# A routed feed-forward layer with diagonal attention: scatter by halves into per-expert regions, dense work reordered beside it, expert loop written out

**Profile.** The page is one execution under the profiler, slowest core; times in us unless marked ns, Lnnn a source line. Parts: engine busy times, 40 slices in busy tenths (PEclk is TensorE's granted clock), DMA queues, the critical chain, the costliest instruction groups (busy, mean ns, idle before and its releaser), DMA issues.

```text
span 375.4 us, 5484 instructions
## 1 busy us (share of the span) xinstructions
PE 238.0 (63%) x1323; PEld 182.4 (49%) x1325; DVE 185.0 (49%) x518; ACT 111.8 (30%) x329; POOL 150.1 (40%) x170
## 2 busy tenths in 40 slices
PE   0699766311111046956999998898878898998100
PEld 0597356211000042632737887677767676786100
DVE  6988844010100048895546555454544545545176
ACT  1333493000000001430332554443444445444000
POOL 6330177777777400000000355455545464455400
PEclk9999989555555558995999999999999999999755
DMA  7997934211111100030000122322222222221199
GB/s 234 319 300 197 352 105 159 73 59 60 55 55 63 39 0 0 0 94 0 2 0 0 38 82 78 82 83 67 74 74 66 75 78 78 74 66 35 43 335 331
DMA packets 35446, 36.86 MB, mean 98 GB/s; under 512 B 5523, under 2 KB 30611, under 8 KB 35075
## 3 DMA queue, kind: packets, MB, share of 16 engines
q1 hardware_dynamic: 28550, 24.67, 22.7%
q0 software_dynamic: 4576, 9.91, 7.9%
q10 hardware_dynamic: 2304, 2.10, 1.6%
HBM read 18.79 MB, written 17.86 MB: 98 GB/s over the span
## 4 chain that ended last, share of the span: by engine, by line
PE 48%; another core or an unknown queue 19%; DVE 15%; issue 6%; ACT 4%; DMA 4%; SPq 2%; POOLq 0%; POOL 0%; DVEq 0%; ACTq 0%
PE PS L899 10%; PE PS L918 10%; PE PS L795 4%; PE PS L796 4%; PE PS L908 3%; PE PS L775 3%; PE PS L816 3%; PE PS L909 3%; PE PS L896 3%; DMA xnT<-ydram 2%; PE PS L892 2%; SPq L324 2%; PE PS L783 2%; DVE st L407 1%
## 5 line engine op out<-in xcount | busy, mean ns | idle before, releaser
L394 POOL DMA_INDIRECT ydram<-fw x79 | 75.6, 957 | 150.9 <-DVE fw L639 130.1
L386 POOL DMA_INDIRECT xslot<-XR,idx x64 | 62.1, 971 | 39.8 <-DVE idx L515 20.6
L918 PE MATMUL PS<-fw 89*128 (+1 forms) x316 | 51.4, 285 | 9.3 <-ACT fw L748 5.7
L783 PE MATMUL PS<-mbd,xnT 128*128 128x128 f32 x64 | 15.1, 369 | 55.3 <-issue 36.1
L918 PEld LDWEIGHTS PS<-fw 89*128 89x128 f32 (+1 forms) x316 | 41.3, 190 | 15.0 <-issue 13.5
L702 ACT ACTIVATE sS<-PS,sbc 128x512 f32<-128x512 f32 (+1 forms) x18 | 12.2, 685 | 116.8 <-PE PS L796 116.8
L631 DVE TENSOR_TENSOR prod<-prod,PS 128x176 f32<-128x176 f32 x79 | 26.6, 337 | 40.7 <-ACT prod L743 23.9
L557 DVE TENSOR_TENSOR prod<-PS,XR 128x512 f32<-128x512 f32 x8 | 5.5, 690 | 75.9 <-remote 71.9
L783 PEld LDWEIGHTS PS<-mbd,xnT 128*128 128x128 f32 x64 | 13.2, 279 | 59.0 <-issue 41.5
L639 DVE TENSOR_SCALAR fw<-PS,fw 128x128 f32<-128x128 f32 x79 | 27.5, 349 | 26.4 <-remote 13.0
L743 ACT ACTIVATE prod<-PS 128x176 f32<-128x176 f32 x79 | 25.0, 316 | 40.1 <-PE PS L899 33.7
(11 more groups left out here) (123 smaller groups left out, 388.6 us busy)
## 6 DMA issues: line engine op xcount, KB each, us to landing
fw<-xslot SPq DMA_DIRECT2D x79, 72.0 KB
xslot<-fw SPq DMA_DIRECT2D x6, 864.0 KB, 9.8
fw<-in_w SPq DMA_DIRECT2D x1, 2816.0 KB, 10.4
X<-in_x SPq DMA_DIRECT2D x4, 512.0 KB, 6.2
XR<-ydram SPq DMA_DIRECT2D x8, 256.0 KB, 4.5
out<-X ACTq DMA_DIRECT2D x16, 128.0 KB, 5.7
xnT<-ydram SPq DMA_DIRECT2D x8, 256.0 KB, 7.8
fw<-in_w SPq DMA_DIRECT2D x1, 1536.0 KB
```

The source lines that it names most:

```text
L386: pool.indirect_dma_start(xslot, bass.IndirectOffsetOnAxis(ap=idx[:, k, t:t + 1], axis=0), XR[:, t, :], None).then_inc(d_sc[k][h], 16)
L394: pool.indirect_dma_start(ydram, bass.IndirectOffsetOnAxis(ap=RX[:, v, P:P + 1].bitcast(I32), axis=0), yb[:, v, :], None).then_inc(d_y[v], 16)
L783: ins = pe.matmul(PS[:, 6 + g % 2, t * P:(t + 1) * P], xnT[:, tile * P:(tile + 1) * P], mbd[:], start=True, stop=True)
L918: ins = pe.matmul(PS[:, 6 + b, 0:P], raT[0:n, b, k * P:(k + 1) * P], w2[0:n, bass.ds(e * 2 * P + k * P, P)], start=(k == 0), stop=(k == 1))
```

**Timings so far.**

| | before |
|---|---|
| median of 3 | 378.11 us (377.54 to 378.95) |
| profiled execution | 377.19 us, span 375.4 us |
| PE busy | 238.0 us, 63% |
| DVE busy | 185.0 us, 49% |
| ACT busy | 111.8 us, 30% |
| POOL busy | 150.1 us, 40% |
| DMA | 36.86 MB, mean 98 GB/s |

**Computes.**

```python
# x: 16 x 256 tokens of 128 features; 16 experts, top 2, 176 hidden; shared part 352 hidden
def attn(x):                       # 16 heads of 8; the score of a token is with itself only
    q, k, v = heads(x) @ Wq.T, heads(x) @ Wk.T, heads(x) @ Wv.T
    probs = softmax((q * k).sum(-1) / sqrt(128), axis=0)      # over the 16 chunks
    return probs[..., None] * v.sum(axis=1)[:, None]
def ffn(x):
    scores = softmax(x @ gate_w + gate_b); top_vals, top_idx = top_k(scores, 2)
    cw = (one_hot(top_idx) * top_vals[..., None]).sum(1)
    a = silu(x @ w1[e] + b1[e]) * (x @ w3[e] + b3[e])          # every expert e
    y = sum_e(cw[e] * (a @ w2[e] + b2[e]))
    z = (silu(x @ sw1 + sb1) * (x @ sw3 + sb3)) @ sw2 + sb2    # shared experts
    return y + z
xn = layernorm(x)
out = x + attn(xn) + ffn(xn)
```

**Patch.**

- Each expert has a region of its own in `xslot`, 33 slots of 128 rows, so a row number needs no count of other experts' tokens. Ranks are computed by halves (16 tiles each), and the scatters of a half wait for that half's indices alone.
- The pads are written after the counts are known, one slot of 128 rows behind the last row of each expert, at an address from a register; the 15 spare slots are written at the start. Each row load reads its slot number into a register.
- Between the scatters GpSimd waits at given points until `up`, `project`, `fold` or `down` have come to a given number.
- `fold` is new: a matmul that subtracts the first row of w13 from the others and writes 127 rows; row 127 of the weights holds the bias, and a column of ones in front of the token features meets it. The bf16 bias matmul is gone. ScalarE and VectorE split the folded weights from PSUM, in 11 parts.
- The dense part is written out in an order that mixes `up`, `down`, `project`, `fold`, scores and attention; its counted loop is gone.
- The expert loop is written out for all 79 slots on TensorE, ScalarE, VectorE and GpSimd (SyncE keeps a counted loop). The tail takes its loads and stores in pairs, but for the last two.

```diff
-FZ = UN
-NF = (NS + FZ - 1) // FZ
+TOK, CWT = P + 1, P + 2
+RS = N // P + 1
+ND = NS - 2 * N // P
+NSL = NE * RS + ND
+NZ = NE + ND
+TAIL = tuple((c, 2) for c in range(0, C - 2, 2)) + ((C - 2, 1), (C - 1, 1))
-NW = 8
+NW = 11
+KEPT = 4
+RAW = 8
+WP = P - 1
+PACE_UP = {8: 3, 11: 4, 12: 5, 14: 6, 16: 7, 31: 11, 33: 12, 38: 13, 40: 14, 48: 16, 50: 17, 58: 19, 60: 20}
+PACE_Y = {18: 1, 19: 2, 22: 3, 23: 4, 27: 5, 29: 6, 32: 7, 34: 8}
+PACE_W = {37: 1, 39: 2, 41: 3, 44: 4, 46: 5, 49: 6, 51: 7, 54: 8, 56: 9, 59: 10, 61: 11}
+PACE_Z = {21: 1, 25: 2, 36: 3, 43: 4, 53: 5, 63: 6}
...
-        xslot = nc.dram_tensor("xslot", (NS * P, ROW), F32).ap()
+        xslot = nc.dram_tensor("xslot", (NSL * P, ROW), F32).ap()
...
-        def steps(eng, run, top=None):
-
-            turns = (NS - 4) // UN
-            for j in range(-1, 3 + UN):
-                run(j, j, True)
-            with eng.Fori(1, turns) as it:
-                loop_it[0] = it
-                if top:
-                    top(it)
-                for u in range(3, 3 + UN):
-                    run(it * UN + u, u, False)
-            for j in range(3 + turns * UN, NS + 4):
-                run(j, j, True)
+        def steps(run):
+
+            for j in range(-1, NS + 4):
+                run(j)
...
@@ SyncE
-            for j in range(0, NS, FZ):
-                n = min(FZ, NS - j)
-                sp.dma_start(xs_v[j:j + n].rearrange("s p r -> p s r"),
-                             fz.rearrange("p (q r) -> p q r", r=ROW)[:, 0:n, :]).then_inc(d_fill, 16)
+            fz_v = fz.rearrange("p (q r) -> p q r", r=ROW)
+            sp.dma_start(xs_v[NE * RS:NSL].rearrange("s p r -> p s r"), fz_v[:, NE:NZ, :]).then_inc(d_fill, 16)
...
+            pad = sp.alloc_register("pad")
+            sp.wait_ge(s_pad, 1)
+            for e in range(NE):
+                sp.reg_load(pad, padr[0:1, e:e + 1])
+                row = sp.snap(pad, min_val=e * RS * P, max_val=e * RS * P + N)
+                sp.dma_start(xslot[bass.ds(row, P), :], fz_v[:, e, :]).then_inc(d_fill, 16)
...
             def load(j, u, used):
 
+                at = slice(j, j + 1) if isinstance(j, int) else bass.ds(j, 1)
+                sp.reg_load(held[u % HELD], emi[1:2, at])
                 if used is not None:
                     sp.wait_ge(d_y[u], 16 * used)
-                sp.dma_start(RX[:, u, :], xs_v[j]).then_inc(d_rx[u], 16)
+                sl = sp.snap(held[u % HELD], min_val=0, max_val=NSL - 1)
+                sp.dma_start(RX[:, u, :], xs_v[bass.ds(sl, 1)].rearrange("s p r -> p (s r)")).then_inc(d_rx[u], 16)
...
-            for c in range(NC):
-                sp.dma_start(landing(c), y_v[:, c * CL:(c + 1) * CL, :, :]).then_inc(d_yl[c], 16)
+            for i, (c, w) in enumerate(TAIL):
+                sp.dma_start(landing(c, w), y_v[:, c * CL:(c + w) * CL, :, :]).then_inc(d_yl[i], 16)
...
@@ GpSimd
-            pool.wait_ge(d_fill, 16 * NF)
...
                     for t in range(half.start, half.stop):
+                        n = k * NT + t
+                        if n in PACE_UP:
+                            pool.wait_ge(s_up, PACE_UP[n])
+                        if n in PACE_Y:
+                            pool.wait_ge(s_y, PACE_Y[n])
+                        if n in PACE_W:
+                            pool.wait_ge(s_w, PACE_W[n])
+                        if n in PACE_Z:
+                            pool.wait_ge(s_z, PACE_Z[n])
                         pool.indirect_dma_start(xslot, bass.IndirectOffsetOnAxis(ap=idx[:, k, t:t + 1], axis=0),
...
@@ VectorE
+            choose(0)
+            rank(0)
+            weigh(0)
+            place(0)
+            index(0, 0)
+            choose(1)
+            rank(1)
+            place(1)
+            index(0, 1)
...
@@ TensorE
+            def fold(q):
+
+                if q:
+                    pe.wait_ge(s_wl, q)
+                else:
+                    pe.wait_ge(l_w13, 16)
+                    pe.wait_ge(s_za, 2)
+                pe.matmul(PS[:, 5, 0:WQ], kc[:, K_FOLD:K_FOLD + P], w13[:, q * WQ:(q + 1) * WQ],
+                          start=True, stop=True).then_inc(s_w, 1)
...
-            down(1, 1, True)
-            for g in range(4, NG):
-                project(g)
-            for g in (2, 3):
-                for c in range(NB):
-                    up(g, g % 2, c)
-            down(2, 0, False)
-            down(3, 1, False)
-            with pe.Fori(2, NG // 2) as it:
-                for b in range(2):
-                    for c in range(NB):
-                        up(it * 2 + b, b, c)
-                for b in range(2):
-                    down(it * 2 + b, b, False)
+            down(1)
+            up(2, 2)
+            project(4)
+            up(3, 0)
+            project(5)
+            up(3, 1)
+            project(6)
+            up(3, 2)
+            project(7)
+            down(2)
+            fold(0)
+            up(4, 0)
+            fold(1)
...
+            down(5)
+            up(6, 2)
+            up(7, 0)
+            up(7, 1)
+            up(7, 2)
+            down(6)
+            down(7)
...
-                    pe.matmul(PS[:, 2 + b, 0:F2], sel[:], bsp[:, bass.ds(e * F2, F2)], start=True, stop=False)
+                    pe.wait_ge(r_xl, j + 1)
                     for k, (x, w) in enumerate(((rxh, w13h), (rxl, w13h), (rxh, w13l))):
-                        ins = pe.matmul(PS[:, 2 + b, 0:F2], x[:, b, :], w[:, bass.ds(e * F2, F2)], start=False, stop=(k == 2))
+                        ins = pe.matmul(PS[:, 2 + b, 0:F2], x[:, b, :], w[:, bass.ds(e * F2, F2)], start=(k == 0), stop=(k == 2))
```

More of the change, by code:

```diff
@@ L64 @@
 K_REV = 512
-K_TILE = K_REV + NE
-K_TOK = K_TILE + NS
+K_SLOT = K_REV + NE
+K_EOFF = K_SLOT + 1
+K_TOK = K_EOFF + NE
 K_TOK2 = K_TOK + NT
 K_PAD = K_TOK2 + NT
-KW = K_PAD + FZ
-NY = 2 * N + FZ * P
+K_FOLD = K_PAD + NZ
+KW = K_FOLD + P
+NY = 2 * N + NZ * P
 class Chain:
@@ L303, in _ @@
                     sp.wait_ge(d_sc[k][h], 16 * (NT // 2))
+            held = [sp.alloc_register(f"slot{v}") for v in range(HELD)]
             def load(j, u, used):
+                at = slice(j, j + 1) if isinstance(j, int) else bass.ds(j, 1)
+                sp.reg_load(held[u % HELD], emi[1:2, at])
                 if used is not None:
                     sp.wait_ge(d_y[u], 16 * used)
-                sp.dma_start(RX[:, u, :], xs_v[j]).then_inc(d_rx[u], 16)
-            sp.wait_ge(s_wl, NW)
+                sl = sp.snap(held[u % HELD], min_val=0, max_val=NSL - 1)
+                sp.dma_start(RX[:, u, :], xs_v[bass.ds(sl, 1)].rearrange("s p r -> p (s r)")).then_inc(d_rx[u], 16)
+            sp.wait_ge(s_w, KEPT)
+            sp.wait_ge(s_em, 1)
             for u in range(UN):
@@ L445, in choose @@
                 pick(half, lg2, MX2, R2, m2)
-                ch.did(dve.tensor_tensor(mbf[:].rearrange("p e t -> p t e")[:, half], m1[:, half], m2[:, half], ALU.add))
+                ch.did(dve.tensor_tensor(mbf[:, h].rearrange("p e t -> p t e"), m1[:, half], m2[:, half], ALU.add))
             def weigh(h):
@@ L483, in _, with rank @@
             norm(7)
[L484 to L501, removed]
+            dve.wait_ge(k_bh, 1)
+            dve.tensor_tensor(blo[:], braw[:], bhi[:].bitcast(F32), ALU.subtract).then_inc(k_bl, 1)
+            def rank(h):
+                ch.sync()
+                dve.wait_ge(k_keep, 1)
+                dve.tensor_tensor_scan(cum[:, h].rearrange("p e t -> p (e t)"), keep.rearrange("p e t -> p (e t)"),
+                                       mbf[:, h].rearrange("p e t -> p (e t)"), 0.0, ALU.mult, ALU.add).then_inc(s_cum, 1)
             def place(h):
                 half = slice(h * HT, (h + 1) * HT)
-                ch.sync(dve.tensor_tensor(slot[:, half], PS[:, 4, :].rearrange("p (e t) -> p t e", e=NE)[:, half],
-                                          se[:, OFF:OFF + 1, :].to_broadcast([P, HT, NE]), ALU.add))
+                dve.wait_ge(s_rk, h + 1)
+                ch.sync(dve.tensor_tensor(slot[:, half], PS[:, 4, h * HT * NE:(h + 1) * HT * NE].rearrange("p (e t) -> p t e", e=NE),
+                                          kc[:, K_EOFF:K_EOFF + NE].rearrange("p (a e) -> p a e", a=1).to_broadcast([P, HT, NE]),
+                                          ALU.add))
             def index(k, h):
@@ L515, in index @@
                 dve.tensor_copy(idx[:, k, half], sm[:, r, half]).then_inc(s_idx, 1)
-            for h in range(2):
-                place(h)
-                index(0, h)
+            choose(0)
[7 more added lines that the diff above has]
+            index(0, 1)
+            dve.wait_ge(s_tot, 1)
+            dve.tensor_tensor(padr[:], PS[0:1, 7, 0:NE], kc[0:1, K_EOFF:K_EOFF + NE], ALU.add).then_inc(s_pad, 1)
+            ch.sync(dve.tensor_scalar(ntl[:], PS[:, 7, 0:NE], 127.0, None, ALU.add))
+            ch.sync(dve.tensor_scalar(ntl[:], ntl[:], 7, None, ALU.arith_shift_right))
+            ch.sync(dve.tensor_copy(se[:, TLF, :], ntl[:]))
```

(263 more changed lines are left out.)

225 lines of the change are left out of this document (88 added, 137 removed).

**Predicted.** The prediction took the kernel as three serial stretches: row scatters, dense work left behind, expert loop. From 378 us it took 60 for overlap, 19 for the written-out loop and 1 for the tail: 298 us, range 276 to 326.

**Effect.** The edit saved 17.2% of the run time.

The changed kernel takes 312.35 us (median of 10, 310.73 to 313.42) against 377.22 us for the kernel before in the same runs: a ratio of 0.828, 95% interval 0.825 to 0.830, or 65 us less. The forecast was 298 us with a range of 276 to 326.

A forecast was written before the change was run, and what follows sets the result against it.

The forecast's parts named there:

- Overlap of scatters and dense work: Before the expert loop: row scatters and dense work, serial over 157 us, run together and end at 142 us, minus 60 us.
- Expert loop written out: Expert loop: 60 steps of the counted part gain 0.31 us each when written out, minus 19 us.
- Bias matmul: Expert loop: the dropped bias matmul lies beside waits on other engines, so nothing was counted for it.
- Tail in pairs: Tail after the expert loop: taking it in pairs gives 1 to 2 us.
- Start: First 45 us: the fill is smaller, but VectorE and TensorE work fills this stretch, so no gain.
- The unfavourable case: Row loads and straight code: a step takes 2.8 us, overlap gained only to a third, about 435 us; slower given 0.03.

**Why the prediction was right, and in which term it was wrong.**

The forecast was 378 us less 60 for the overlap, 19 for the expert loop written out and 1 for the tail: 298 us. The measured 312.4 us lie within the range of 276 to 326, since the largest term was right; the centre was 14 us too low, since the second term measured nothing.

**The main cause of the measured outcome is the waits between the row scatters.** Before, GpSimd issued 64 indirect DMAs (the row scatters to `xslot`) with hardly a pause, one each 1.26 us, and TensorE, whose work did not depend on them, got through 24.5 us of work in 91 us; the other 54.5 us came afterwards, with GpSimd idle. With nineteen such waits put into the kernel before and nothing else changed, it took 320.8 us against 375.6 (ratio 0.856). The whole change has 0.828. With the waits taken out of the changed kernel and everything else of it kept, it took 352.1 us (ratio 0.953). By the ratios, that is 0.125 of 377 us lost (47 us) when the waits go, and 54 us won when they come alone; everything else of the change, without them, gives 18 us.

**Overlap of scatters and dense work, forecast minus 60 us: right.** The expert loop began at 144.8 us instead of 204.5, 59.7 us sooner. The prediction read the idle TensorE of that stretch as held up by the scatters, not as waiting for data. That reading carried the forecast, and both runs on the waits bear it out. Beside the waits the new order and the start by halves are the smaller part, 11 us by the ratios (0.856 to 0.828). Holding the first scatter until both halves were indexed moved the ratio from 0.828 to 0.853, 9 us, though the times differ by 4 us alone (316.3 and 312.4, on different chips). What the order of the dense work is worth by itself was not tried.

**Expert loop written out, forecast minus 19 us: wrong.** The failing step took the written-out head's 1.54 us a slot against the counted part's 1.85 as the price of the counted loop. Written out alone, the loop of the kernel before gave a ratio of 0.997 (0.992 to 1.001), nothing. The changed kernel shows the same two rates with no counted loop on these engines, 14 slots in its first 20 us and 11 in the next. What differs in the head is that its first slots run before any result scatter: 13 slots beside 9 scatters in 20 us.

What a slot costs is set by the result scatters, the indirect DMAs by which GpSimd writes each slot's result to memory. Without them the loop took 97.2 us instead of 142.4, and the kernel 0.711 of the time before. With every second one the loop took 97.3 us and the ratio was again 0.711. The trace of the changed kernel shows a cycle of 5.48 us for three slots: three scatters 1.26 us apart, then VectorE and ScalarE both stand still for over 1 us though their inputs are ready, and GpSimd idles for 2.0 us until the next result. That the cycle arises because a slot alone takes 1.25 us and a scatter 1.26 us, so that GpSimd cannot fall back into step, fits these numbers but was not tested. The buffers are not what the loop waits for: no first transpose of a slot waited for its rows, and the scatters looked at landed 2 to 3 us after their issue. The rows for this were at hand before: in the loop of the kernel before GpSimd was busy 72.7 of 147 us, half the time, with scatters, and the prediction applied its own reading of scatters to the row scatters only.

**Bias matmul, counted as nothing: consistent.** The bf16 matmul for the bias fell away from every slot. On one chip the old loop, written out and with the bias matmul, took 136.3 us; loops without it 134.7 and 136.2 us. No run removed it alone. It might count once the scatters are fewer, since TensorE was busy all of a 55 us stretch without them; no run shows it.

**Tail in pairs, forecast 1 to 2 us: right.** From the landing of the last scatter to the end it takes 19.2 us (295.3 to 314.5) instead of 20.4 (355.0 to 375.4).

**Start, forecast nothing: right.** The smaller fill cut the DMA share of the first 45 us from 0.96 to 0.66, and they are as long as they were: VectorE was busy 37.7 us of them and still is 37.2.

**The unfavourable case did not come.** The prediction feared that a row load that first reads its slot number from memory, and code written out, might bring a step to 2.8 us and the kernel to 435 us. The loads kept ahead: without result scatters the same loads served a slot in 1.25 us.

The sum without the loop's term, 378 less 60 and 1, is 317 us; the profiled execution took 316.3, the median is 312.4. What makes the last 4 to 5 us is open: the profiled loops written out with all their scatters took from 134.7 to 142.4 us in different runs, and the longest of these is that of the changed kernel's profile.

A port shared by two engines was a candidate for the stalls. The Trainium skill ("SBUF — State Buffer", section "Who interferes with whom") says that on the engine side only the pair of ports of VectorE and GpSimd is contended, and that TensorE and ScalarE never wait for anyone. The trace does not fit that as an account of this case, since both were held: in the kernel before, the matmul records of one product of TensorE, with no wait between them, came 0.7 or 1.4 us apart beside the scatters, where the product ahead of it had taken 2.84 us for 24; in the loop of the changed kernel ScalarE stood idle for 1.15 us with its input ready. What is held (the issue of instructions, the signals between engines, or something else) no run here tells, nor whether the issuing of the scatters or the traffic they cause holds it; both stay open.

**What to carry to other kernels.**

Where GpSimd issues indirect DMAs in a long row, look at the idle time of engines that do not depend on them: idle put down to "issue", between instructions without a wait, is a hold-up. Waits that break up the row can then give more than the rest of a rearrangement: here 54 us alone, where the rest alone gave 18. Try pacing on every such row, and count the scatters of a loop against what GpSimd can issue: at one each 2.5 us they were free, in bursts at one each 1.26 us, 1.8 us a slot in the mean, they made the loop over a third longer. Pacing inside the loop was not tried. A faster head of a loop is no evidence on the loop's form until what else differs there, here the missing scatters, has been counted.

**What was not expected of the hardware.**

- Back-to-back indirect DMAs by GpSimd slow engines that share nothing with them in the program: from 80 to 120 us in the changed kernel with its waits taken out, TensorE was busy 8.5 of 40 us (5.78 and 2.73) and VectorE and ScalarE not at all. The granted clock there was 0.50, the 1.2 GHz level; it was 1.00 from 60 to 65 us, with TensorE busy 3.0 of 5 us, and 0.52 in the next 5 us, with 1.6 busy.
- The hold-up does not come with the first scatters: in the kernel before they started at 45.5 us and TensorE kept its rate until about 60 us, some eleven scatters later; with the waits taken out of the changed kernel they started at 34.6 us and it kept its rate until about 61 us, some nineteen scatters later. In the expert loop a stall followed every three. So no count of scatters is a threshold, and what decides the onset is open.
- Half the scatters cost nothing at all (loop 97.3 us against 97.2), all of them 44 us (0.828 less 0.711, of 377 us): no single price for one scatter describes both.
